# Signing all of w1 before w2, each piece in its own place, and starting the first product of the FFN beside the last attention units

## What was changed

- The order of the pieces: all 8 pieces of w1, then all 8 of w2, still two a step. w2 is loaded and summed first, w1 second; their raw places are exchanged.
- Each sign piece has a place of its own (two in the end of w2T's place, the others over the raw pieces of w1 that have been signed), and `sign` no longer waits for a transpose.
- `first_half(0, 0)` stands at the end of step 18 and `first_half(0, 1)` at the end of step 19; it waits for the transposes of w1 alone. Those of w2 are waited for ahead of the pairs, and, since `nrm` lies over sign pieces of w2, ahead of the first two centrings.
- PSUM banks of `ps_s` and `ps_h` are exchanged. b1's rows lie in `h_buf`, ln_g's in `hT`; ln_g is loaded after the last `mm1`, ln_b after the last `mm2`, and the last two transposes of w2 are queued behind those two loads.
- The inverse scales are made with fewer instructions, in two steps (`inverses`, `inverse_rests`), and the last b2 accumulation is queued after the steps.

```diff
--- before.py
+++ after.py
@@ -67,7 +67,7 @@
         ctx_raw = stage[:, 0:E * KD * D]
-        w_raw = [stage[:, KF * D:2 * KF * D], stage[:, 0:KF * D]]
+        w_raw = [stage[:, 0:KF * D], stage[:, KF * D:2 * KF * D]]
         ct = sb("ct", [P, E * CT_E], F16)
@@ -94,13 +94,15 @@
-        h32 = sb("h32", [P, D], F32)
-        h_half = sb("h_half", [P, 2, D], F16)
+        h_buf = sb("h_buf", [P, 2 * D], F32)
+        h32 = h_buf[:, 0:D]
+        h_half = h_buf[:, D:2 * D].bitcast(F16).rearrange("p (h d) -> p h d", h=2)
         silu1 = sb("silu1", [P, D], F32)
...
         q_row = sb("q_row", [P, 2, D], F32)
+        inv_first = sb("inv_first", [6, T // 2 * P], BF16)
@@ -181,22 +183,29 @@
-        hid = [stage[:, n * F:(n + 1) * F] for n in range(2)]
-        nrm = [stage[:, (2 + n) * F:(3 + n) * F] for n in range(2)]
-        b1_rows = w_raw[0][:, 0:PIECE].bitcast(BF16)[0:6, :]
-        inv_rows = w_raw[0][:, PIECE:2 * PIECE].bitcast(BF16)[0:6, :]
-        wq_late = w_raw[0][:, 2 * PIECE:3 * PIECE].bitcast(F16).rearrange("p (w n) -> p w n", w=2)
-        q2 = [w_raw[0][:, 2 * PIECE + n * F:2 * PIECE + (n + 1) * F] for n in range(2)]
-        q2T = [w_raw[0][:, 2 * PIECE + 2 * F + n * F // 2:2 * PIECE + 2 * F + (n + 1) * F // 2].bitcast(F16) for n in range(2)]
-        wq_soon = w2T[:, KF - 4:KF, :].rearrange("p (w k) o -> p w (k o)", w=2)
+        hid = [w_raw[0][:, n * F:(n + 1) * F] for n in range(2)]
+        nrm = [w_raw[0][:, (2 + n) * F:(3 + n) * F] for n in range(2)]
+        q2 = [w_raw[1][:, n * F:(n + 1) * F] for n in range(2)]
+        q2T = [w_raw[1][:, 2 * F + n * F // 2:2 * F + (n + 1) * F // 2].bitcast(F16) for n in range(2)]
+        wq_first = w2T[:, KF - 4:KF, :].rearrange("p (n k) o -> p n (k o)", n=2)
         junk = halves[:, 0:PIECE]
-        def wq(k):
-            return wq_soon if k < PIECES // 2 else wq_late
+        def wq(n):
+            if n < 2:
+                return wq_first[:, n, :]
+            at = (n - 2) * PIECE // 2 if n < PIECES else n * PIECE // 2
+            return w_raw[0][:, at:at + PIECE // 2].bitcast(F16)
+        b1_rows = h_buf[:, :].bitcast(BF16)[0:6, :]
+        inv_rows = [inv_first[:, :], silu1[:, :].bitcast(BF16)[0:6, :]]
         ctf = ct[:, :].bitcast(F32)
-        g_bc = ctf[:, 0:F]
+        g_bc = hT[:, :].bitcast(F32)
         b_bc = ctf[:, F:2 * F]
@@ -212,8 +221,8 @@
-        ps_s = [bank(0), bank(1)]
-        ps_h = bank(2).bitcast(F16)
+        ps_s = [bank(2), bank(1)]
+        ps_h = bank(0).bitcast(F16)
         ps_g = bank(3).bitcast(F16)
@@ -247,8 +256,8 @@
         rounded, wq_ok = sem("rounded"), sem("wq_ok")
-        wT_in = [sem("w1T_in"), sem("w2T_in")]
-        lnp_in, b1_rows_in = sem("lnp_in"), sem("b1_rows_in")
+        wT_in = [[sem(f"w{w + 1}T_in{h}") for h in range(2)] for w in range(2)]
+        ln_g_in, ln_b_in, b1_rows_in = sem("ln_g_in"), sem("ln_b_in"), sem("b1_rows_in")
         res_ok = [sem(f"res_ok{m}") for m in range(4)]
@@ -265,15 +274,15 @@
-        SUMS = {3: ((0, 0), (0, 1), (0, 2)), 4: ((0, 3), (0, 4), (0, 5)), 5: ((0, 6), (0, 7)),
-                6: ((1, 0), (1, 1)), 7: ((1, 2), (1, 3)), 8: ((1, 4), (1, 5)), 9: ((1, 6), (1, 7))}
+        SUMS = {3: ((1, 0), (1, 1), (1, 2)), 4: ((1, 3), (1, 4), (1, 5)), 5: ((1, 6), (1, 7)),
+                6: ((0, 0), (0, 1)), 7: ((0, 2), (0, 3)), 8: ((0, 4), (0, 5)), 9: ((0, 6), (0, 7))}
         MEAN = 10
...
-        def piece_of(i, first):
-            return i - first if 0 <= i - first < PIECES else None
+        def pieces_of(i, first):
+            return (2 * (i - first), 2 * (i - first) + 1) if 0 <= i - first < PIECES else ()
@@ -314,33 +323,35 @@
             sp.wait_ge(x_head, 16 * (HEAD - 2))
-            sp.dma_start(w_raw[0].rearrange("p (c d) -> p c d", d=D), w1_v).then_inc(w_in[0], 16)
+            sp.dma_start(w_raw[1].rearrange("p (c f) -> p c f", f=F), w2_v).then_inc(w_in[1], 16)
             sp.wait_ge(chi_ok, E)
             sp.wait_ge(clo_ok, E)
-            sp.dma_start(w_raw[1].rearrange("p (c f) -> p c f", f=F), w2_v).then_inc(w_in[1], 16)
-            def weight_T(w, k):
-                sp.wait_ge(wq_ok, 2 * k + w + 1)
+            sp.dma_start(w_raw[0].rearrange("p (c d) -> p c d", d=D), w1_v).then_inc(w_in[0], 16)
+            def weight_T(n):
+                w, k = divmod(n, PIECES)
+                sp.wait_ge(wq_ok, n + 1)
                 if w == 1 and k == 6:
-                    for v in range(2):
-                        sp.wait_ge(wT_in[v], 16 * 4)
-                dst = halves[:, (w * PIECES + k) * PIECE:(w * PIECES + k + 1) * PIECE]
-                sp.dma_start_transpose(dst.rearrange("p (n r) -> p n r", r=P), wq(k)[:, w, :]).then_inc(wT_in[w], 16)
-            weight_T(0, 0)
+                    sp.wait_ge(wT_in[0][0], 16 * PIECES // 2)
+                sp.dma_start_transpose(halves[:, n * PIECE:(n + 1) * PIECE].rearrange("p (n r) -> p n r", r=P),
+                                       wq(n)).then_inc(wT_in[w][2 * k // PIECES], 16)
+            for n in range(PIECES):
+                weight_T(n)
+            sp.wait_ge(b1_step, 5)
+            sp.wait_ge(hlo_ok, T)
+            sp.wait_ge(trh, T)
             for r, part in enumerate((0, 1, 2, 0, 1, 0)):
-                sp.wait_ge(b1_step, 5)
                 sp.dma_start(b1_rows[r:r + 1, :].rearrange("a (t p) -> a t p", p=P),
                              b1_s[:, part, :].rearrange("t (a p) -> t a p", a=1)).then_inc(b1_rows_in, 16)
-            for k in range(PIECES):
-                for w in range(2):
-                    if (w, k) != (0, 0):
-                        weight_T(w, k)
+            for n in range(PIECES, 2 * PIECES - 2):
+                weight_T(n)
+            sp.wait_ge(mm1, UNITS)
+            sp.dma_start(g_bc, ln_g.rearrange("(a d) -> a d", a=1).broadcast_to([P, F])).then_inc(ln_g_in, 16)
+            weight_T(2 * PIECES - 2)
             sp.wait_ge(mm2, UNITS)
-            sp.dma_start(g_bc, ln_g.rearrange("(a d) -> a d", a=1).broadcast_to([P, F])).then_inc(lnp_in, 16)
-            sp.dma_start(b_bc, ln_b.rearrange("(a d) -> a d", a=1).broadcast_to([P, F])).then_inc(lnp_in, 16)
+            sp.dma_start(b_bc, ln_b.rearrange("(a d) -> a d", a=1).broadcast_to([P, F])).then_inc(ln_b_in, 16)
+            weight_T(2 * PIECES - 1)
             for p in range(2):
@@ -422,15 +433,14 @@
                     nc.gpsimd.tensor_tensor(h_half[:, 1, :], h32[:, :], h_half[:, 0, :], ALU.subtract).then_inc(hlo_ok, 1)
-                if slot(j) and j % 4 == 3:
+                if slot(j) and j % 4 == 3 and j + 1 < T:
                     residual(j // 4)
-                rnd = piece_of(i, ROUND0)
-                if rnd is not None:
-                    if rnd == 0:
-                        pool.wait_ge(winv_ok, 1)
-                    for w in range(2):
-                        piece = raw_piece(w, rnd)
-                        nc.gpsimd.tensor_scalar(piece, piece, winv[:, w:w + 1], MAGIC, ALU.mult, ALU.add).then_inc(rounded, 1)
+                if i == ROUND0:
+                    pool.wait_ge(winv_ok, 1)
+                for n in pieces_of(i, ROUND0):
+                    w, k = divmod(n, PIECES)
+                    piece = raw_piece(w, k)
+                    nc.gpsimd.tensor_scalar(piece, piece, winv[:, w:w + 1], MAGIC, ALU.mult, ALU.add).then_inc(rounded, 1)
@@ -458,6 +468,7 @@
+            residual(T // 4 - 1)
             for n in range(PAIRS):
@@ -518,20 +529,30 @@
-            def sign(w, k):
-                apart(act, (rounded, 2 * k + w + 1), (wT_in[w], 16 * k))
+            def sign(n):
+                w, k = divmod(n, PIECES)
+                apart(act, (rounded, n + 1))
                 if w == 0:
-                    dst, src = wq(k)[:, 0, :], w_raw[0][:, k * PIECE:(k + 1) * PIECE]
+                    dst, src = wq(n), w_raw[0][:, k * PIECE:(k + 1) * PIECE]
                 else:
-                    dst = wq(k)[:, 1, :].rearrange("p (b c r) -> p c b r", b=2, c=KD)
+                    dst = wq(n).rearrange("p (b c r) -> p c b r", b=2, c=KD)
                     src = raw_piece(1, k).rearrange("p c (b r) -> p c b r", b=2)
...
+            def silu2_half(t, p, half):
+                apart(act, (z_ok, 2 * t + half + 1), (cen_ok, t - 1), (ssq_ok, t - 1))
+                part = slice(half * F // 2, (half + 1) * F // 2)
+                nc.scalar.activation(hid[p][:, part], ps_z[:, part], ACT.Silu, scale=a1[:, t:t + 1]).then_inc(act_ok, 1)
+            def silu2(t, p):
+                for half in range(2):
+                    silu2_half(t, p, half)
...
                 p = i % 2
-                cut = piece_of(i, CUT0)
+                cut = pieces_of(i, CUT0)
                 j = i - 1
@@ -544,8 +565,8 @@
                     evacuate_h(i + 1)
-                if cut is not None:
-                    sign(0, cut)
+                if cut:
+                    sign(cut[0])
                 if i < 2:
@@ -556,8 +577,10 @@
                     h_high(i + 2, p)
```

(113 more changed lines are left out.)

## The computation

```python
def weight_quant(w):
    scale = 1.0 / jnp.clip(jnp.mean(jnp.abs(w)), 1e-05)
    q = jnp.clip(jnp.round(w * scale), -1.0, 1.0) / scale
    return w + jax.lax.stop_gradient(q - w)

def bitlinear158(x, w, b):
    xq = act_quant(rms_norm(x))
    wq = weight_quant(w)
    return jnp.einsum('bsd,od->bso', xq, wq) + b

def _L0_ffn_ref(x, w1, b1, ln_g, ln_b, w2, b2):
    h = jax.nn.silu(bitlinear158(x, w1, b1))
    h = jax.nn.gelu(h, approximate=False)
    h = layer_norm(h, ln_g, ln_b)
    return bitlinear158(h, w2, b2)
...
x = x + _L0_xattn_ref(_layernorm(x, axis=-1), itok_BxS_13_99985, ctx_2048, ctx_2048, ctx_2048)
x = x + _L0_ffn_ref(_layernorm(x, axis=-1), L0_ffn_w1, L0_ffn_b1, L0_ffn_ln_g, L0_ffn_ln_b, L0_ffn_w2, L0_ffn_b2)
```

## Baseline

| | |
|---|---|
| time, median of 3 runs (lowest, highest) | 384.27 us (384.18, 385.35) |
| profiled execution, own time | 385.96 us |
| its span | 384.2 us |
| mean granted TensorE clock | 0.95 |
| TensorE matmul busy | 300.7 us (78%) |
| VectorE busy | 300.9 us (78%) |
| ScalarE busy | 276.2 us (72%) |
| GpSimd busy | 214.4 us (56%) |
| DMA moved | 31.90 MB |

### Its profile

How to read it: one execution, slowest core, us unless ns; L and a number is a source line. 1 busy time by engine, 2 the same in 40 slices (tenths; PEclk the granted TensorE clock), 3 DMA queues, 4 the chain that set the end, 5 groups by cost and what they waited for, 6 DMA issues and landing times.

```text
span 384.2 us, 6157 instructions
## 1 busy us (share of the span) xinstructions
PE 300.7 (78%) x1802; PEld 146.6 (38%) x1802; DVE 300.9 (78%) x513; ACT 276.2 (72%) x302; POOL 214.4 (56%) x262
## 2 busy tenths in 40 slices
PE   0329679999989959975794798989898989896283
PEld 0225445455545524432231243434343433433141
DVE  5769764589989886898626939898989899899931
ACT  3845856999984837466159889999998989896400
POOL 2470376457767984476402245748484756667632
PEclk9999999999999998999698579999999999999859
DMA  6917976100060294478780000000000000000001
GB/s 240 300 49 220 342 288 263 55 3 0 3 111 1 41 157 83 84 108 138 193 191 0 2 1 0 27 29 27 29 29 29 28 27 29 27 29 27 28 29 55
DMA packets 26959, 31.90 MB, mean 83 GB/s; under 512 B 17952, under 2 KB 17968, under 8 KB 26160
## 3 DMA queue, kind: packets, MB, share of 16 engines
q1 hardware_dynamic: 22256, 18.92, 16.8%
q0 software_dynamic: 4672, 12.59, 13.1%
HBM read 23.09 MB, written 4.19 MB: 71 GB/s over the span
## 4 chain that ended last, share of the span: by engine, by line
PE 55%; DVE 17%; issue 12%; POOL 5%; ACT 5%; DMA 4%; POOLq 0%; DVEq 0%; ACTq 0%
PE ps L1057 16%; PE ps L1134 15%; PE ps L1156 11%; PE ps L1138 4%; PE ps L1149 4%; DMA halves<-halves 2%; DVE stage L946 2%; PE ps L1021 2%; DVE pair_s L950 2%; DMA halves<-stage 1%; ACT gT L539 1%; POOL h_half L424 1%; DVE halves L747 1%; DVE stage L933 1%; PE ps L1040 1%
## 5 line engine op out<-in xcount | busy, mean ns | idle before, releaser
L1134 PE MATMUL ps<-halves,q1T 128*128 128x512 f16 x256 | 67.1, 409 | 20.6 <-issue 19.8
L1057 PE MATMUL ps<-ct,gT 128*128 x228 | 55.4, 395 | 7.0 <-ACT gT L539 6.1
L1057 PE MATMUL ps<-ct,hT 128*128 x228 | 57.3, 390 | 4.2 <-issue 4.1
L1156 PE MATMUL ps<-halves,stage 128*128 128x512 f16 x256 | 59.5, 387 | 1.2 <-DVE stage L933 1.2
L456 POOL DMA_INDIRECT out_dram<-ct,gidx x16 | 27.9, 1745 | 35.9 <-DVE ct L970 34.7
L1134 PEld LDWEIGHTS ps<-halves,q1T 128*128 128x128 f16 x256 | 24.5, 103 | 57.3 <-issue 35.3
L574 ACT ACTIVATE stage<-ps,a 128x1024 f32<-128x1024 f32 x32 | 34.7, 1105 | 14.6 <-PE ps L1138 14.5
L946 DVE SCALAR_TENSOR_TENSOR stage<-stage,pair_s,ct 128x2048 f32<-128x2048 f32 x16 | 37.5, 2343 | 1.4 <-POOL pair_s L442 1.4
L941 DVE SCALAR_TENSOR_TENSOR stage<-stage,pair_s,ct 128x2048 f32<-128x2048 f32 x16 | 37.6, 2353 | 0.6
L1156 PEld LDWEIGHTS ps<-halves,stage 128*128 128x128 f16 x256 | 24.6, 100 | 32.2 <-issue 4.8
L950 DVE TENSOR_REDUCE pair_s<-stage 128x1 f32<-128x2048 f32 x16 | 36.4, 2277 | 0.0
(11 more groups left out here) (174 smaller groups left out, 591.5 us busy)
## 6 DMA issues: line engine op xcount, KB each, us to landing
stage<-in_L_ffn_w_dram SPq DMA_DIRECT2D x2, 4096.0 KB, 14.4
stage<-in_ctx_dram SPq DMA_DIRECT2D x4, 1024.0 KB, 9.0
x_slots<-in_L_ffn_b_dram POOLq DMA_DIRECT2D x4, 1024.0 KB, 9.9
ct<-in_L_ffn_ln_g_dram SPq DMA_DIRECT2D x1, 1024.0 KB, 5.3
ct<-in_L_ffn_ln_b_dram SPq DMA_DIRECT2D x1, 1024.0 KB, 7.8
x_slots<-in_x_dram,gidx POOLq DMA_INDIRECT x16, 3.7
out_dram<-ct,gidx POOLq DMA_INDIRECT x16, 4.1
halves<-halves SPq DMA_TRANSPOSE x8, 3.1
```

The lines of the kernel that those rows point to most:

```text
L1057: last = nc.tensor.matmul(dst, lhsT(a * KD + k), ct[:, bass.ds(off + (b * KD + k) * D, D)], start=(n == 0 and k == 0), stop=(n == 2 and k ...
L1134: nc.tensor.matmul(ps_z[:, c], q1T[:, t * D + k * P:t * D + (k + 1) * P], w1T[:, c.start // P:c.stop // P, k, :], start=(k == 0), stop=False)
L1156: last = nc.tensor.matmul(ps_o[p], q2T[p][:, k * P:(k + 1) * P], w2T[:, k, :], start=(k == 0), stop=(k == KF - 1))
```

## Expected

The prediction took waits for DMA transposes, ScalarE's before sign pieces and TensorE's before z of tiles 0 and 1, to be on the path: 384.3 - 6 - 6.5 is about 372 us, range 366 to 378.

## Measured

New time over old: 0.9722, so faster.

| | before | changed |
|---|---|---|
| time, median of 4 runs (lowest, highest) | 384.23 us (383.17, 385.35) | 372.85 us (372.05, 374.25) |
| ratio, 95% interval | | 0.9722 (0.9678 to 0.9767) |
| profiled execution: own time, span | 385.96, 384.2 us | 374.25, 372.5 us |
| VectorE, ScalarE, TensorE busy | 300.9, 276.2, 300.7 us | 298.6, 275.7, 296.3 us |

The work is the same and the idle time went; TensorE's 4.4 us less are the same 1802 matmuls, of which fewer ran at the lower clock.

A forecast was written before the change was run, and what follows sets the result against it.

The forecast's parts named there:

- The step on the units: Last attention units, 125 to 190 us: without ScalarE's waits for transposes before signs, the units take 6 us less.
- The step on z: After the last unit: no 2.50 us wait for transposes, three halves of z near 7.2 us instead of 13.7; gives 6.5 us.
- The step that both gains reach the end: Behind z the pairs of tiles run as before, so the 6 and 6.5 us both reach the end.
- The risk that was allowed for: Centring of tile 1 waits for the last piece of w2, queued behind the load of ln_b; 0 to 3 us.
- The way to a slower kernel: Transposes, b2 and two parameter loads saturate DMA; last unit and centring each wait some 7 us: 386 us; slower 0.03.

## Afterwards

### Why the prediction was right, and where its sizes were off

The prediction was 372 us (366 to 378) and the changed kernel took 372.85 us, ratio 0.9722 (0.9678 to 0.9767) against 384.23 us.

**The main cause.** Two engines no longer wait for late DMA transposes: ScalarE before it may write the next sign piece, and TensorE before z of tile 0. From the first matmul of the 12.0 us unit, the fifteenth of 19, to the end of the span it took 247.5 us before and 235.6 after, 11.9 us less; the units end 7.2 us sooner, and the stretch behind them up to the last SiLU of tile 1 is 6.1 us shorter. With only ScalarE's wait put back into the changed kernel it took 380.15 us against 372.85, 8.4 us longer on that count: ScalarE stood 8.05 us before a sign, and TensorE 7.64 us for the copy of gT queued behind it. With only z of tile 0 put back behind the units and behind all transposes of w2, it was 4.1 us longer on that count, with medians of 378.61 us over all four runs and 375.37 us over the two fastest. With both put back the median was 382.89 us beside 382.94 us for the kernel before, and 10.7 us of the 11.9 were gone on the trace's count; by its three fastest runs about 4 us stay with the other edits, none of which was tried alone.

**Which edit removed the first wait is open.** With ScalarE's wait put back alone the 12.0 us unit still took 7.6 us, and with both waits put back 7.8 us; the stall of 8.05 us came eight signs later, where the kernel before had none. In the kernel before the loads of b1's rows stood between the first transpose and the second, and the second, issued at 133.26 us behind the b2 accumulation of 131.55 us, was the one that ScalarE stood 3.54 us for. The change moved those loads away. So the new order of the pieces and loads is enough to free that unit, and the places of their own keep ScalarE out of the later waits; nothing was run with the old order and places of their own.

**The step on the units (6 us expected).** It read two idle times of ScalarE, 3.54 and 2.46 us, both ended by a transpose, and took the 12.0 us unit to fall to 7.5 or 8 us and the later one to give 2 us. The first came to the size given, 7.9 us, but part of it by a way that the step did not name: TensorE, kept idle 3.29 us, ran the next product at the lower clock, in 4.12 us instead of 2.76. The later stretch was mis-sized. From the last unit's first matmul (169.82 us before, 166.14 us after) to the end of the last product it took 16.4 us before and 13.1 us after, 3.3 us less, although z of tile 0 now held that path up by 1.4 us. There too the clock was left out: TensorE ran the last product in 4.33 us before and in 2.76 us after. In sum the units ended 7.2 us sooner, of which 2.9 us are the clock. That the step's 6 us came so near is in part luck.

**The step on z (6.5 us expected).** From the end of the units to the last SiLU of tile 1 it took 14.0 us before and 7.9 after, 6.1 us less, so the term held. Its reason held in part. It put the cost of the half of z beside the last unit at nothing: that half held back the transposes of g, and with z of tile 0 put back behind the units the units ended 1.4 us sooner, and the last SiLU was 1.9 us later, not the 2.4 us of one more half. At the end of the span 0.4 us of it was left. More came from not waiting for w2, which cost 3.7 us more on the trace's count when put back: an idle stretch and, behind it, eight matmuls in 3.29 us that take 1.89 at the full clock. The kernel before had the same, 3.35 us for the first eight.

**The step that both gains reach the end.** It missed by 1.4 us: 13.3 us at the last SiLU of tile 1 became 11.9 us at the end. The loss lies in the first pairs. In the kernel before TensorE ran there at the lower clock in one stretch, three halves of z in a row:

```profile
213.25 3.57 PE L1134 MATMUL ps<-halves,q1T 128*128 128x512 f16 x8 [7.01 <-issue]
...
217.71 3.59 PE L1134 MATMUL ps<-halves,q1T 128*128 128x512 f16 x8
...
222.20 3.59 PE L1134 MATMUL ps<-halves,q1T 128*128 128x512 f16 x8
```

In the changed kernel it fell twice, for one half and, 20 us later, for two, and the second time VectorE had to wait for it (timelines of TensorE, then of VectorE):

```profile
200.34 3.57 PE L1115 MATMUL ps<-halves,q1T 128*128 128x512 f16 x8 [8.04 <-ACT stage L545]
...
204.63 1.90 PE L1115 MATMUL ps<-halves,q1T 128*128 128x512 f16 x8
...
220.72 2.88 PE L1115 MATMUL ps<-halves,q1T 128*128 128x512 f16 x8 [2.12 <-issue]
...
224.50 3.59 PE L1115 MATMUL ps<-halves,q1T 128*128 128x512 f16 x8
```

```profile
232.34 0.75 DVE L993 SCALAR_TENSOR_TENSOR ct<-ps,pair_s,x_slots 128x512 f32<-128x512 f32 x1 [2.05 <-PE ps L1189]
235.59 1.22 DVE L952 TENSOR_SCALAR stage<-ps 128x2048 f16<-128x2048 f16 x1 [2.51 <-PE ps L1182]
```

Over eight kernels the stretch from the last SiLU of tile 1 to the centring of tile 4 took 48.6 to 48.7 us in the three that had the one fall (before; z back behind the units; z behind w2) and 49.6 to 49.9 us in the five that had two. So two falls in place of one went with 0.9 to 1.2 us more; no run was made to keep the clock from falling, so that the fall is the cause is read from the traces and not shown. In the changed kernel the lead even grew to 15.7 us at the centring of tile 2, where the kernel before had its three slow halves behind it, and fell to 12.1 us at tile 4. A reading that seemed as good, the 5.48 us that VectorE stands for the rows of inverse scales, was tried: with those rows made sooner the first centring started 1.3 us sooner, and the kernel took 373.25 us, 0.2 us less on the trace's count. That wait was absorbed.

**The risk that was allowed for (0 to 3 us).** The last piece of w2, queued behind the load of ln_b, was to delay the centring of tile 1. It cost nothing: the centring of tile 0 waited for the inverse rows, and no centring for a DMA. The way to a slower kernel, DMA engines so full that the last unit and the centring wait, came in its first half only: the profile's DMA share was 1.04 from 175 to 180 us and 1.22 from 180 to 185 us (0.66 and 0.73 before), and the slowest transpose landed 11.0 us after its issue, but no engine waited for a DMA.

**What the prediction did not see** is why a transpose of 3.1 us could be waited for at all. The b2 accumulation, a 1 MB DMA of GpSimd, was in flight. With all four moved behind the units the kernel in which every sign waits took 369.93 us (ratio 0.9682, 0.964 to 0.973), with no idle time before any sign. That is 2.9 us less than the changed kernel by the medians and 1.5 us less on the trace's count, with intervals that overlap. The change took ScalarE out of the way of a late DMA; keeping the DMA from being late did at least as well. The Trainium skill says in "DMA: Bandwidth & Descriptors", "Issuing engines are not separate DMA queues", that DMAs run on the same 16 DMA engines and interleave, whichever engine started them; the traces agree: transposes of SyncE landed after at most 14.1 us beside GpSimd's accumulation, and after at most 8.0 us (the last, behind ln_b) without it.

### What to carry to other kernels

Where an engine with an in-order queue waits for a DMA to reuse a small buffer, look at what stands behind that wait in its queue, and at what other DMA was in flight when it was long: in the kernel in which every sign waits the median transpose landed after 3.1 us, and one that took 14.1 us stopped ScalarE for 8.05. A place for each piece and a large transfer kept out of the stretch are two cures of the same wait, and the order in which small transfers are issued around a large one is a third thing to look at. A wait put back into the changed kernel need not come back as the wait that was there before: compare where it falls as well as what it costs. A gain won at one point is to be followed to the end: here the lead went from 13.3 us to 15.7 and then to 11.9, as TensorE's slow stretches moved.

### What the runs showed of the hardware

- TensorE's clock fell here behind idle stretches of its own. After 7.64 us of idle time twelve matmuls took 4.47 us instead of 2.76, and after 8.04 us eight took 3.57 us instead of 1.90; the granted clock of such a stretch was 0.50, which is 1.2 GHz of 2.4. The Trainium skill names these two levels in "TensorE: Matmul & The Clock Gate", "What's actually happening", and the runs agree. So a late DMA was paid twice here: in the wait and in the work behind it.
- A b2 accumulation costs VectorE as well. The subtraction into q_row took 2.52 us where GpSimd had issued the accumulation just ahead of its rounding, and 1.15 us in the same unit where the accumulation was moved away; the first line is of the changed kernel, the second of the one with b2 late (timelines of VectorE):

```profile
161.53 2.52 DVE L899 TENSOR_TENSOR q_row<-x_slots,mv 128x512 f32<-128x512 f32 x1
```

```profile
158.72 1.15 DVE L903 TENSOR_TENSOR q_row<-x_slots,mv 128x512 f32<-128x512 f32 x1
```

  An accumulation earlier, the same instruction took 3.18 us in the changed kernel and 0.71 us with b2 late. The rounding runs beside it in both kernels; whether the issue or the transfer in flight does it was not separated.
- In this case the kernels with waits put back varied more. With both, eight runs spread over 8.8 us (376.52 to 385.33), and with one of them four runs each over 6.7 us (ScalarE's) and 7.8 us (TensorE's); four runs of the changed kernel spread over 2.2 us, and four with b2 moved over 2.5 us. The reason was not tried.
